# A two-layer block on one core: the first iteration written in another order on every engine

## The chip, the core and the metric

The program runs on one core of a Trainium2 chip. The metric is the device time of one execution in microseconds (us), taken as the median of several runs. The core has TensorE (PE, matrix products; its weight loads are listed as PEld), VectorE (DVE), ScalarE (ACT), GpSimd (POOL) and SyncE (SP), which here issues all DMAs. Each engine works through its own list of instructions in order, and engines wait for each other by semaphores.

## What is computed

For 8 sequences of 1024 tokens of width 128 (all float32), an attention block and a mixture-of-experts block, each behind a layer norm with modulation and gates that come from a vector `c`:

```python
mod = (_silu(L0_c) @ L0_wmod).reshape(L0_c.shape[0], 6, 1, -1)
sa, ca, ga, sb, cb, gb = (mod[:, 0], mod[:, 1], mod[:, 2], mod[:, 3], mod[:, 4], mod[:, 5])
ga = (2 * (ga >= 0) - 1) * jnp.maximum(jnp.abs(ga), 0.25)
gb = (2 * (gb >= 0) - 1) * jnp.maximum(jnp.abs(gb), 0.25)
h = _layernorm(x) * (1 + ca) + sa
x = x + ga * attn(h)      # x_norm = LN(h); Q, K = elu(.)+1; V; causal linear attention; o_w;
                          # x1 = h + attn; x1 + f2(gelu(f1(LN(x1))))
h = _layernorm(x) * (1 + cb) + sb
x = x + gb * ffn(h)       # sigmoid gate over 16 experts in 4 groups, 2 groups and 4 experts chosen;
                          # y = sum over experts of comb * w2(silu(w1 h) * w3 h), plus a shared expert
```

The causal linear attention carries a state of 64 x 128 (and a sum of keys) along the tokens of a sequence.

## The kernel before

The work goes in 8 steps. A step takes 512 tokens (`TILES` = 4 tiles of 128) of each of two sequences, called q = 0 and q = 1. Every step passes through four phases. `m` loads x, takes its statistics, normalises it into `u` and scales and shifts it with the modulation rows into `h`. `p` takes the statistics of `h`, normalises it into `u1`, transposes it, forms v, then qk, then `qT` and `kT` by exp, relu and VectorE's `p_elu`. `a` runs four attention positions (one per tile: scores, mask, sums, `a_x1`), the MLP (`f1`, gelu, `f2`), then X, its norm and the router. `c` runs the experts in pairs, 8 units and one shared unit for each q. One iteration runs four steps in different phases: `iteration(c, s, p, m)`. The first, `iteration(None, 0, 1, 2)`, has no experts yet: it does attention, MLP and router of step 0, `p` of step 1 and `m` of step 2. Ahead of it stands the setup, with `m` and `p` of step 0 and `m` of step 1.

Nothing but the code's order sets the order of work. Within an iteration each engine goes through 20 slots `n`, and at each slot the written conditions say which helpers are called. The MLP sits in slot 6 (`MLP_SLOT`). Semaphores order the engines among each other, and `chain` makes VectorE wait for its own last result.

The weights of the products with three terms (`product`, L288: high times high, low times high, high times low) have to be split on VectorE into a rounded part and a rest: `split` is a cast (L1082) and a subtraction (L1083). There are splits for f1, w1, w3, w2 and the shared expert. `sign_of` and `clamp` (L1087 to L1093) form the gates ga and gb, in columns (`modc`) and in rows (`gate_a`, 128 x 1024). `modulation_rows` (L1110, L1113) copies the modulation products out of PSUM. `s_weights` and `s_modr` tell the others that parts of this are ready. TensorE's fold (L303 to L315) multiplies v's and o's weights and the norm's biases together; it waits for all eight modulation copies.

GpSimd forms the inverse roots (`inv_std`, L765 to L771), scales and shifts u into h (L779, L783), adds the output bias (`p_hb`, L788), gates x1 and adds x (L792, L798). A norm is done half by VectorE (`normalise`, L882 to L887) and half by ScalarE (L584).

Of the kernel before, what the change touches and what calls it, by code (L numbers as in the profile page):

```python
# [27 lines left out]
P = 128  # L28
# [22 lines left out]
def layer_kernel(nc, a):  # L51
# [4 lines left out]
    with ExitStack() as ctx:  # L56
# [97 lines left out]
        y = sb("y", [P, W])  # L154
        o = sb("o", [P, 2, TILES, D])
# [62 lines left out]
        raw_w1, raw_w3, raw_w2 = X, Xo, h2T  # L218
# [25 lines left out]
        def _(sp):  # L244
# [10 lines left out]

            get(SMALL, small_in)
            load_x(xa, xa_in, 0)
# [29 lines left out]
        def _(pe):  # L287
# [34 lines left out]

            def p_transpose(p, q):
                pe.wait_ge(u1_ready, 2 * p + q + 1)
# [142 lines left out]
            def c_down(c, n, s):  # L467
# [5 lines left out]
                if n == 0 and s is None:  # L473

                    pe.wait_ge(out_ready, 2 * c)
                rows = slice(0, P) if uu < UNITS else slice(F, P)
# [25 lines left out]
            def iteration(c, s, p, m):  # L502
                for n in range(2 * ALLU + 2):
                    mlp = n == MLP_SLOT and s is not None
                    shared = n % ALLU == UNITS
                    if mlp:
                        if c is None:
                            pe.wait_ge(s_weights, 2)
# [11 lines left out]
                    if s is not None and n == 18:  # L520
                        c_up(s, 0, None)
                    if p is not None and n == (17 if c is not None else 9):
# [7 lines left out]
                    if p is not None and n == 3:  # L530
                        p_transpose(p, 0)
                        p_transpose(p, 1)
                    if s is not None and n == 7:
                        a_y2T(s, 0)
                        a_y2T(s, 1)
                    if c is not None and 1 <= n < 2 * ALLU and not mlp:
# [6 lines left out]
                    if p is not None and n == 5:  # L543
                        p_qk(p, 0)
                    if s is not None and n == 5:
                        a_transpose2(s, 0)
                        a_transpose2(s, 1)
                    if p is not None and n == 5:
                        p_qk(p, 1)
                    if p is not None and n == (2 * ALLU + 1 if c is not None else 13):  # L550
# [5 lines left out]
                    if p is not None and n == 4:  # L556
# [4 lines left out]
                    if p is not None and n == (18 if c is not None else 11):  # L561
# [14 lines left out]
        def _(act):  # L576
# [27 lines left out]

            def p_exp(p, q):
                act.wait_ge(qk_ps, 2 * p + q + 1)
                act.activation(eqk[q], psP[:, q, :], ACT.Exp, bias=bqk[:, 0:1])

            def p_relu(p, q):
                act.activation(rqk[:, q, :], psP[:, q, :], ACT.Relu, bias=bqk[:, 0:1]).then_inc(qk_relu, 1)  # L610
# [25 lines left out]
            def a_y2(s, q):  # L636
                act.wait_ge(f2_ps, 2 * FC * s + FC * q + FC)
                b = seq(s, q)
# [39 lines left out]
            for q in range(2):  # L678
                p_norm(0, q)
# [3 lines left out]
            for q in range(2):  # L683
# [625 lines left out]
```

## Time and profile before

| | us |
|---|---|
| median of 3 runs (745.27 to 748.35) | 746.67 |
| the profiled execution | 746.72 |
| its span | 744.9 |

| stretch of the span | TensorE busy | VectorE | ScalarE | GpSimd | granted clock |
|---|---|---|---|---|---|
| 0 to 48.5 us (setup, to the first position) | 27.2 | 39.1 | 16.5 | 18.9 | 0.72 |
| 48.5 to 63.2 us (positions) | 10.9 | 9.4 | 4.3 | 3.6 | 0.50 |
| 63.2 to 88.8 us (last position to X) | 20.8 | 10.9 | 11.3 | 12.0 | 0.89 |
| 88.8 to 114 us (X, its norm, router) | 13.0 | 18.4 | 11.4 | 9.3 | 0.64 |
| 114 to 197 us (an iteration with experts) | 75.6 | 59.6 | 47.0 | 46.3 | 0.96 |

Busy times are in us. The clock is the one that TensorE was granted, as a share of full speed, 2.4 GHz; half of it is 1.2 GHz. A stretch in which no engine is busy throughout is one in which the engines wait for each other in turn, and there the order of each engine's list matters.

### The profile page before, as it was taken

The page shows a single profiled execution, that of the slowest core. Times are in us where ns is not written, and L with a number is a line of the kernel's source. Part 1 is how long each engine was busy: PE and PEld are TensorE (multiplying, and loading weights), DVE is VectorE, ACT ScalarE, POOL GpSimd, SP SyncE. Part 2 cuts the span into 40 slices and gives each one's busy share as a digit, 9 for nine tenths or more (in the row PEclk, how much of TensorE's full clock was granted, in tenths as well). Part 3 has the DMA queues.
Part 4 walks back from the last instruction along what each step waited for, and adds up shares of the span by engine and source line. Part 5 has one row for each costly group of instructions (what it writes and reads, how often), then busy time and mean ns, then how long its engine had stood idle before and what let it go on. Part 6 is the DMA issues. An engine that isn't in the chain of part 4 may idle for free.

```text
span 744.9 us, 9327 instructions
## 1 busy us (share of the span) xinstructions
PE 649.2 (87%) x2952; PEld 457.5 (61%) x2952; DVE 519.6 (70%) x1533; ACT 395.9 (53%) x697; POOL 380.5 (51%) x373
## 2 busy tenths in 40 slices
PE   4666759997999889997999889997999999899996
PEld 2544446665675666665675666666675766566674
DVE  6995367649883888649883898649882887268552
ACT  2504634675547735675547735674447642564543
POOL 2714243466554764466554764466554543445453
PEclk9556958999999999999999999999999999899998
DMA  8200020000020003000020003000010002000100
GB/s 243 60 0 1 29 57 1 0 1 15 18 83 1 0 15 100 1 1 14 22 79 0 2 14 101 0 1 15 17 56 0 1 15 72 0 2 14 43 15 15
DMA packets 29649, 20.92 MB, mean 28 GB/s; under 512 B 2144, under 2 KB 27680, under 8 KB 29600
## 3 DMA queue, kind: packets, MB, share of 16 engines
q1 hardware_dynamic: 29600, 20.33, 8.7%
q8 instruction: 24, 0.39, 0.2%
q14 instruction: 25, 0.20, 0.1%
HBM read 11.93 MB, written 4.19 MB: 22 GB/s over the span
## 4 chain that ended last, share of the span: by engine, by line
PE 52%; DVE 23%; ACT 12%; POOL 7%; issue 4%; DMA 1%; SPq 0%; POOLq 0%; DVEq 0%; ACTq 0%
PE psR L407 7%; DVE un L885 5%; PE psA L290 4%; PE psA L292 3%; ACT u L584 3%; PE psA L291 3%; PE psB L290 3%; POOL hid_l L807 3%; PE psB L292 3%; PE psB L291 3%; PE psY L290 3%; DVE hid L1070 3%; PE psR L380 3%; PE psC L465 2%; PE psR L319 2%
## 5 line engine op out<-in xcount | busy, mean ns | idle before, releaser
L807 POOL TENSOR_TENSOR hid_l<-hid,hid_h 128x512 fp32r<-128x512 f32 x144 | 186.4, 1294 | 257.9 <-ACT hid_h L669 257.3
L1061 DVE TENSOR_TENSOR gu<-psB,g 128x512 f32<-128x512 f32 x128 | 87.8, 686 | 134.5 <-ACT g L662 120.2
L662 ACT ACTIVATE g<-psA 128x512 f32<-128x512 f32 x128 | 75.5, 590 | 101.2 <-PE psA L292 100.6
L669 ACT ACTIVATE hid_h<-hid 128x512 fp32r<-128x512 f32 x144 | 90.3, 627 | 67.1 <-DVE hid L1070 60.4
L1070 DVE TENSOR_TENSOR hid<-psC,gu 128x512 f32<-128x512 f32 x128 | 87.7, 685 | 7.7 <-PE psC L465 5.2
L290 PE MATMUL psY<-hid_h,w_h 128*128 128x512 f32 x144 | 64.1, 445 | 8.9 <-POOL hid_l L807 8.4
L465 PE MATMUL psC<-combT,sel 128*128 128x512 f32 x128 | 58.3, 455 | 13.1 <-DVE hid L1070 10.8
L407 PE MATMUL psR<-gf,f 128*128 128x512 f32 x128 | 63.8, 592 | 0.0
L290 PE MATMUL psA<-h_h,w_h 128*128 128x512 f32 x128 | 62.6, 489 | 0.4
L291 PE MATMUL psY<-hid_h,w_l 128*128 128x512 f32 x144 | 57.9, 402 | 0.0
L292 PE MATMUL psY<-hid_l,w_h 128*128 128x512 f32 x144 | 57.7, 400 | 0.0
L290 PE MATMUL psB<-h_h,w_h 128*128 128x512 f32 x128 | 51.7, 404 | 2.3 <-DVE gu L1061 2.3
L292 PE MATMUL psB<-h_l,w_h 128*128 128x512 f32 x128 | 51.3, 401 | 0.0
L292 PE MATMUL psA<-h_l,w_h 128*128 128x512 f32 x128 | 51.2, 400 | 0.0
L291 PE MATMUL psB<-h_h,w_l 128*128 128x512 f32 x128 | 51.2, 400 | 0.0
L291 PE MATMUL psA<-h_h,w_l 128*128 128x512 f32 x128 | 51.0, 398 | 0.0
L465 PEld LDWEIGHTS psC<-combT,sel 128*128 128x128 f32 x128 | 24.2, 189 | 36.6 <-DVE hid L1070 24.7
L584 ACT ACTIVATE u<-h,shift_h,rstd_h 128x128 f32<-128x128 f32 x64 | 26.1, 483 | 34.9 <-POOL shift_h L771 34.9
L319 PE MATMUL psR<-ident,un 128*128 128x128 f32 x128 | 20.9, 316 | 24.9 <-DVE un L885 24.9
L290 PEld LDWEIGHTS psY<-hid_h,w_h 128*128 128x128 f32 x144 | 27.8, 193 | 20.2 <-issue 16.4
L319 PEld LDWEIGHTS psR<-ident,un 128*128 128x128 f32 x128 | 16.5, 161 | 34.4 <-DVE un L885 34.4
L290 PEld LDWEIGHTS psA<-h_h,w_h 128*128 128x128 f32 x128 | 24.7, 193 | 14.8 <-issue 4.9
(210 smaller groups left out, 1486.6 us busy)
## 6 DMA issues: line engine op xcount, KB each, us to landing
xa<-in_x SPq DMA_DIRECT2D x16, 256.0 KB, 3.3
xb<-in_x SPq DMA_DIRECT2D x16, 256.0 KB, 4.3
Xo<-X SPq DMA_DIRECT2D x8, 512.0 KB, 3.2
out<-o SPq DMA_DIRECT2D x16, 256.0 KB, 2.3
X<-in_w1T SPq DMA_DIRECT2D x1, 512.0 KB, 5.4
Xo<-in_w3T SPq DMA_DIRECT2D x1, 512.0 KB, 6.2
h2T<-in_w2T SPq DMA_DIRECT2D x1, 512.0 KB, 6.2
y<-in_sel SPq DMA_DIRECT2D x1, 512.0 KB, 6.0
```

The source lines that it names most:

```text
L290: pe.matmul(out, w_h, x_h, start=start, stop=False)
L291: pe.matmul(out, w_l, x_h, start=False, stop=False)
L292: return pe.matmul(out, w_h, x_l, start=False, stop=stop)
L319: last = pe.transpose(bank[:, t * P:(t + 1) * P], src[:, t, :], ident[:, :])
L407: pe.matmul(psR[:, q, :], f2[:, j, :], gf[:, i % GF, :], start=(j == 0), stop=(j == FC - 1)).then_inc(f2_ps, 1)
L465: pe.matmul(psC[:, :], sel[:, uu, :], combT[:, q, :], start=True, stop=True).then_inc(comb_ps, 1)
L584: last = act.activation(dst[:, q, t, :], src[:, q, t, :], ACT.Identity, scale=rstd[name][:, k:k + 1], bias=shift[name][:, k:k + 1])
L662: act.activation(g[:, n % 2, :], psA[:, :], ACT.Silu).then_inc(silu_done, 1)
L669: act.activation(hid_h[rows, n % 3, :], hid[rows, n % 3, :], ACT.Copy).then_inc(hid_hi, 1)
L807: pool.tensor_tensor(hid_l[:, n % 3, :], hid[:, n % 3, :], hid_h[:, n % 3, :].bitcast(F32), ALU.subtract).then_inc(hid_lo, 1)
L1061: dve.tensor_tensor(gu[:, n % 2, :], psB[:, :], g[:, n % 2, :], ALU.mult).then_inc(gu_ready, 1)
L1070: dve.tensor_tensor(hid[:, n % 3, :], psC[:, :], gu[:, n % 2, :], ALU.mult).then_inc(hid_ready, 1)
```

## The change

All of it lies in the setup and in the first iteration. SyncE issues x of step 0 ahead of the small inputs. TensorE does qk ahead of v for step 0, into PSUM banks of their own, and transposes, v and qk of step 1 later in the iteration; kt and the scores of step 1 move behind the router's products. ScalarE loads the tables of exp and gelu by an operation on a column named `warm`, and the normalisation of x for step 2 goes between the gelus. VectorE takes the statistics of h ahead of the last modulation copies, does half of u1's norm, and moves the gates' signs and clamps and the splits of w1, w3, w2 and the shared expert from before the first positions into slot 6. GpSimd does scale and shift of step 2 in slot 7, before X's inverse root. w2 is loaded into `gu`.

```diff
@@ SyncE
-            get(SMALL, small_in)
             load_x(xa, xa_in, 0)
+            get(SMALL, small_in)
@@ TensorE, setup
+            def first_qk(q):
+                pe.wait_ge(u1T_ready, q + 1)
+                pe.matmul((psA, psB)[q][:, :], wqk[:, :], u1T[:, q, :], start=True, stop=True).then_inc(qk_ps, 1)
...
             pe.wait_ge(s_weights, 1)
             for q in range(2):
-                p_v(0, q)
+                first_qk(q)
+            pe.wait_ge(s_weights, 2)
             for q in range(2):
-                p_qk(0, q)
+                first_v(q)
@@ ScalarE
+            def tables_of(func):
+                act.activation(warm[:, :], vecs[:, 0:1], func)
...
                             a_gelu(s, i)
+                            if i in (3, 5) and c is None:
+                                m_norm(m, i // 4)
@@ GpSimd
                         if c is None:
+                            inv_std("x", m)
                             pool.wait_ge(s_modr, NSEQ // 2 + 1)
...
+                    if c is None and n == 7:
+                        for q in range(2):
+                            m_scale(m, q)
+                            m_shift(m, q)
                     if s is not None and n == 9:
                         inv_std("X", s)
@@ VectorE, setup
-            modulation_rows(NSEQ // 2 - 1)
             for q in range(2):
                 p_stats(0, q, halves=2)
-            for k in range(8):
-                m_stats(1, k)
-            aggregate("x", 1)
+            modulation_rows(NSEQ // 2 - 1)
...
+            normalise(u1, h, "h", 1).then_inc(u1_ready, 1)
...
-            split_moe(w1_h, w1_l, flat(raw_w1))
             p_v(0, 1)
-            split_moe(w3_h, w3_l, flat(raw_w3))
@@ VectorE, slots of the first iteration
+                elif n == 3:
+                    dve.wait_ge(moe_in, 16 * len(MOE))
+                    dve.tensor_copy(sel[:, :, :].rearrange("p u m -> p (u m)"), raw_sel).then_inc(s_weights, 1)
+                elif n == MLP_SLOT:
+                    sign_rows = h2T[:, :, :].rearrange("p a b -> p (a b)")
...
+                    sign_of(gate_a, sign_rows)
+                    clamp(gate_a, sign_rows).then_inc(s_modr, 1)
+                    split_moe(w1_h, w1_l, flat(raw_w1))
+                    split_moe(w3_h, w3_l, flat(raw_w3))
+                    split(w1_h[:, UNITS, :], w1_l[:, UNITS, :], raw_sh[:, 0, 0:P])
+                    split(w2_h[F:P, UNITS, :], w2_l[F:P, UNITS, :], raw_sh[F:P, 1, 0:P]).then_inc(s_weights, 1)
                     split_moe(w2_h, w2_l, raw_w2[:, :, :].rearrange("p a b -> p (a b)")).then_inc(s_weights, 1)
```

On VectorE, between the u2 differences and X. The names are out<-in without their numbers: `x` in `st_x` stands for x and for x1. Before, nothing but the statistics of x for step 2 stood there:

```order
L971 TENSOR_TENSOR u2T_l<-psR,u2T_h 128x512
L967 CAST u2T_h<-psR 128x512
L971 TENSOR_TENSOR u2T_l<-psR,u2T_h 128x512
L874 BN_STATS st_x<-xa 128x6 x8
L879 BN_AGGR mv_x<-st_x 128x2 x8
L978 TENSOR_TENSOR X<-psR,xg 128x512 x2
```

Now the list ahead of X ends with the clamp of the gate rows and ten operations that split weights:

```order
L1134 TENSOR_TENSOR modr<-modr,h2T 128x1024
L1135 SCALAR_TENSOR_TENSOR modr<-modr,h2T 128x1024
L1124 CAST w_h<-X 128x1024
L1125 TENSOR_TENSOR w_l<-X,w_h 128x1024
L1124 CAST w_h<-Xo 128x1024
L1125 TENSOR_TENSOR w_l<-Xo,w_h 128x1024
L1124 CAST w_h<-hid 128x128
L1125 TENSOR_TENSOR w_l<-hid,w_h 128x128
L1124 CAST w_h<-hid 64x128
L1125 TENSOR_TENSOR w_l<-hid,w_h 64x128
L1124 CAST w_h<-gu 128x1024
L1125 TENSOR_TENSOR w_l<-gu,w_h 128x1024
```

X follows directly behind these. The raw w1 and w3 lie in the tiles X and Xo until they are split.

On GpSimd, from the last operation of x1's root to X's root, before:

```order
L771 TENSOR_TENSOR shift_x<-negm_x,rstd_x 128x8
L792 TENSOR_TENSOR xg<-x,modr 128x512
L798 TENSOR_TENSOR xg<-xg,xb 128x512
L792 TENSOR_TENSOR xg<-x,modr 128x512
L798 TENSOR_TENSOR xg<-xg,xb 128x512
L788 TENSOR_TENSOR hb<-h,ob_row 128x512 x2
L765 TENSOR_TENSOR ve_x<-mv_x,eps 128x8
```

And now, from the end of the root of x for step 2:

```order
L807 TENSOR_TENSOR shift_x<-negm_x,rstd_x 128x8
L828 TENSOR_TENSOR xg<-x,modr 128x512
L834 TENSOR_TENSOR xg<-xg,xb 128x512
L828 TENSOR_TENSOR xg<-x,modr 128x512
L834 TENSOR_TENSOR xg<-xg,xb 128x512
L824 TENSOR_TENSOR hb<-h,ob_row 128x512 x2
L815 TENSOR_TENSOR u<-u,modr 128x512
L819 TENSOR_TENSOR h<-u,modr 128x512
L815 TENSOR_TENSOR u<-u,modr 128x512
L819 TENSOR_TENSOR h<-u,modr 128x512
L801 TENSOR_TENSOR ve_X<-mv_X,eps 128x8
```

The root of x moved ahead of the gates, and scale and shift of step 2 from behind X's root to ahead of it; the first gate (L828) waits for VectorE's clamp.

On VectorE in the setup, from the second half of h on, before:

```order
L1124 TENSOR_TENSOR h<-u,modr 128x512
L1110 COPY modr<-psY 128x3x128
L1110 COPY modr<-psP 128x3x128
L1113 TENSOR_SCALAR modr<-modr 128x128 x2
L874 BN_STATS st_h<-h 128x6 x8
L879 BN_AGGR mv_h<-st_h 128x2 x8
L874 BN_STATS st_x<-xa 128x6 x8
L879 BN_AGGR mv_x<-st_x 128x2 x8
L1133 COPY o<-psB 128x128
```

And now:

```order
L1166 TENSOR_TENSOR h<-u,modr 128x512
L915 BN_STATS st_h<-h 128x6 x8
L920 BN_AGGR mv_h<-st_h 128x2 x8
L1152 COPY modr<-psY 128x3x128
L1152 COPY modr<-psP 128x3x128
L1155 TENSOR_SCALAR modr<-modr 128x128 x2
L1174 COPY o<-psB 128x128
```

The two copies, for which TensorE's fold waits, stand behind the statistics of h, and the statistics of x for step 1 are no longer between them and the copy that waits for the fold.

## Rows read from the trace of the kernel before

**Rows 1.** Windows: stretch, its length, busy us of each engine, clock, DMA.

```profile
88.80:114.00 25.20, 12.95 (x55) 10.08 (x55) 18.44 (x79) 11.41 (x22) 9.34 (x9) 0.64 0.20 63
114.00:197.00 83.00, 75.58 (x345) 52.61 (x345) 59.55 (x172) 46.97 (x84) 46.27 (x45) 0.96 0.01 4
```

**Rows 2.** Timeline of SyncE: start, us, queue, line, DMA.

```profile
2.13 0.43 SPq L254 DMA_DIRECT2D f1b<-in_f1b  x1
```

**Rows 3.** Windows of 1 us (the last number: GB/s), the start.

```profile
6.00:7.00 1.00, 0.95 (x2) 0.68 (x3) 0.27 (x2) 0.00 (x0) 0.00 (x0) 1.00 1.08 306
```

**Rows 4.** Timeline of ScalarE: start, us, operation, [idle before, released by].

```profile
4.97 0.21 ACT L578 ACTIVATE silu_c<-cT 128x8 f32<-128x8 f32 x1 [2.96 <-DMA f1b<-in_f1b]
...
38.30 0.69 ACT L607 ACTIVATE u<-psP,bqk 128x512 f32<-128x512 f32 x1 [3.63 <-PE psP L338]
...
42.42 0.60 ACT L614 ACTIVATE kt<-psP 128x512 f32<-128x512 f32 x1 [2.86 <-PE psP L343]
...
96.11 1.65 ACT L584 ACTIVATE un<-X,shift_X,rstd_X 128x128 f32<-128x128 f32 x4 [2.76 <-POOL shift_X L771]
```

**Rows 5.** Timeline of VectorE, up to x1's statistics.

```profile
6.74 1.77 DVE L874 BATCH_NORM_STATS2 st_x<-xa 128x6 f32<-128x128 f32 x8 [0.83 <-DMA xa<-in_x]
...
33.36 2.17 DVE L1083 TENSOR_TENSOR w_l<-X,w_h 128x1024 fp32r<-128x1024 f32 x1
...
41.25 0.69 DVE L1087 TENSOR_SCALAR un<-modr 128x1024 f32<-128x1024 f32 x1
...
46.10 1.21 DVE L1092 TENSOR_TENSOR modr<-modr,un 128x1024 f32<-128x1024 f32 x1
...
48.49 0.28 DVE L939 TENSOR_TENSOR state<-state,psR 128x129 f32<-128x129 f32 x1
...
52.65 0.28 DVE L939 TENSOR_TENSOR state<-state,psR 128x129 f32<-128x129 f32 x1
...
54.98 1.23 DVE L1083 TENSOR_TENSOR w_l<-h2T,w_h 128x1024 fp32r<-128x1024 f32 x1
...
56.53 0.29 DVE L939 TENSOR_TENSOR state<-state,psR 128x129 f32<-128x129 f32 x1
...
63.23 0.29 DVE L939 TENSOR_TENSOR state<-state,psR 128x129 f32<-128x129 f32 x1 [4.98 <-PE psR L383]
...
65.06 0.64 DVE L879 BATCH_NORM_AGGREGATE mv_x<-st_x 128x2 f32<-128x6 f32 x8
```

**Rows 6.** Timeline of GpSimd, scale and shift of step 1.

```profile
32.74 1.71 POOL L779 TENSOR_TENSOR u<-u,modr 128x512 f32<-128x512 f32 x1
34.53 2.13 POOL L783 TENSOR_TENSOR h<-u,modr 128x512 f32<-128x512 f32 x1
```

**Rows 7.** Timeline of TensorE: first and last of the fold, and the gate.

```profile
17.38 1.81 PE L303 MATMUL psA<-silu_c,xg 128*128 128x8 f32 x8 [3.65 <-DVE modr L1110]
...
19.89 1.85 PE L310 MATMUL psY<-vecs,g 128*128 128x1 f32 x8
...
101.73 3.60 PE L422 MATMUL psR<-gate_w,h2T 128*128 128x16 f32 x16
```

**Rows 8.** Timeline of VectorE, from the norm of x1 to mv_X.

```profile
67.77 3.15 DVE L885 TENSOR_SCALAR un<-x,mv_x,rstd_x 128x128 f32<-128x128 f32 x4 [0.86 <-POOL rstd_x L768]
72.29 0.69 DVE L971 TENSOR_TENSOR u2T_l<-psR,u2T_h 128x512 fp32r<-128x512 f32 x1 [1.38 <-ACT u2T_h L627]
...
88.79 0.69 DVE L978 TENSOR_TENSOR X<-psR,xg 128x512 f32<-128x512 f32 x1 [12.26 <-PE psR L412]
...
92.16 0.64 DVE L879 BATCH_NORM_AGGREGATE mv_X<-st_X 128x2 f32<-128x6 f32 x8
```

**Rows 9.** Chain of waits, in order of time: start, us, what.

```profile
114.60 0.63 PE psR L374 x4
...
120.83 0.37 PE psR L374 x4
...
125.42 0.37 PE psR L374 x4
```

More of the change, by code:

```diff
@@ L529, in iteration @@
                         a_scores(None, s, n + 1)
-                    if p is not None and n == 3:
+                    if p is not None and n == (3 if c is not None else 4):
                         p_transpose(p, 0)
@@ L555, in iteration @@
                         a_sums(s, n)
-                    if p is not None and n == 4:
+                    if p is not None and n == 4 and c is not None:
                         p_v(p, 0)
@@ L560, in iteration @@
                         c_yT(c, 0)
-                    if p is not None and n == (18 if c is not None else 11):
+                    if p is not None and n == 18:
                         a_scores(c, p, 0)
@@ L677, in _ @@
                 m_norm(0, q)
-            for q in range(2):
-                p_norm(0, q)
+            tables_of(ACT.Exp)
+            p_norm(0, 0)
             for q in range(2):
@@ L682, in _ @@
             act.wait_ge(s_weights, 1)
-            for q in range(2):
-                m_norm(1, q)
             for k in range(2):
@@ L720, in iteration @@
                         p_u1T(p, 1)
+                        if c is None:
+                            tables_of(ACT.Gelu)
                     if c is not None and n == 4:
@@ L726, in iteration @@
                         a_u2hi(s)
-                    if p is not None and n == 5:
+                    if p is not None and n == (5 if c is not None else 7):
                         p_exp(p, 0)
@@ L743, in iteration @@
                         a_tanh(s)
-                    if p is not None and n == (17 if c is not None else 10):
+                    if p is not None and n == 17:
                         p_kt(p)
@@ L1146, in _ @@
             dve.tensor_scalar(wv[:, :], wvo, vecs[:, LN1W:LN1W + 1], None, ALU.mult).then_inc(s_weights, 1)
+            for k in range(8):
+                m_stats(1, k)
+            aggregate("x", 1)
             def split_moe(hi, lo, src):
@@ L1153, in _ @@
             split(f1_h[:, :, :].rearrange("p a b -> p (a b)"), f1_l[:, :, :].rearrange("p a b -> p (a b)"), raw_f1[:, 0, :])
-            chain(dve.tensor_scalar(modc[:, CB, :], modc[:, CB, :], 1.0, None, ALU.add))
-            for gate in (GA, GB):
-                sign_of(modc[:, gate, :], rank[:, 0:NSEQ])
-                chain(clamp(modc[:, gate, :], rank[:, 0:NSEQ]))
-            chain(dve.tensor_scalar(gaf2b[:, :], modc[:, GA, :], vecs[:, F2B:F2B + 1], None, ALU.mult))
+            gate_a = modr[:, ROW_GA, :, :].rearrange("p b d -> p (b d)")
@@ L1244, in iteration @@
                         p_stats(m, 0)
-                    if p is not None and n == (18 if c is not None else 12):
+                    if p is not None and n == 18:
                         a_mask(p, 0)
```

109 lines of the change are left out of this document (71 added, 38 removed).

## The prediction

> **What bounds the kernel now.** I read the windows first. From 114 us on TensorE is busy for nine tenths of the time at a granted clock of 0.96, and the diff leaves that part alone. In the last stretch of the first iteration it is not so: 12.95 us of TensorE in 25.2 us, VectorE 18.44 us [rows 1]. So the question is when the next iteration starts, and I follow the first one along the chain of waits and the timelines of the engines. Three things are to be seen. VectorE works through setup (splits of weights, signs and clamps of gate rows) while TensorE waits for it, so that the first attention position begins at 48.49 us though its inputs could be ready sooner [rows 5]. Then a position costs 3.88 us (52.65 to 56.53 [rows 5]). Then comes the MLP, where VectorE idles for 12.26 us before it is next used, for X [rows 8]. The change fills that idle stretch with the setup. What it gains before the stretch is clear; what it pays in it decides.
>
> The profiled execution took 746.72 us (span 744.9 us), the median is 746.67 us, so the sum against the one holds for the other.
>
> **The start.** x is now issued ahead of the four small inputs. The last small one was issued at 2.13 us [rows 2] and released ScalarE at 4.97 us [rows 4], 2.84 us later. It now stands behind the two issues of x, 0.98 us: 5.95 us at the earliest. At the latest it also waits until the 0.52 MB of x have flowed, at 0.306 MB per us [rows 3] 1.7 us: 6.7 us. VectorE can't profit from an early x, because its copy of silu_c still stands ahead of the statistics of x; that copy ended 0.93 us after the input landed, the statistics began at 6.74 us [rows 5]. So the landing that changes nothing is 5.8 us; I take 6.4 us, less 0.16 us for a wait on x that goes: **0.4 us lost**, bounds 0.1 gained and 0.9 lost. The statistics of h move ahead of the last two modulation copies, but must still wait for GpSimd's half of h: 0.15 us gained.
>
> **The fold of weights.** TensorE's fold began at 17.38 us, on the last modulation copy, and ended at 21.74 us [rows 7]: 4.36 us. The copies now come after h's statistics, so the fold runs from 21.15 to 25.5 us, and VectorE, which had statistics of x to do before, stands still for 4 us. Then the three copies, wqk and the second half of u1 (four operations of 0.3 us, GpSimd idle) end at 28.05 us. The transposes start 2.2 us later than before.
>
> **First attention.** From there the new order gains. Exp's table is loaded and qk comes before v: the two exps start at 31.2 and 32.4 us, where the second had started at 38.30 us [rows 4], late because VectorE split w1 in between (its subtraction alone 2.17 us [rows 5]). The four elu operations end at 35.6 us, the copy of kt starts at 36.8 instead of 42.42 us [rows 4], and the masks wait for no setup: the first position reaches VectorE at 42.2 instead of 48.49 us [rows 5], 6.3 us earlier.
>
> **Four positions.** Before, three steps from one to the next took 4.16, 3.88 and 6.70 us, since setup, a split of w2 and a norm stood between [rows 5]. Now all fit in 3.88 us. mv_x1 is ready 9.3 us earlier, at 56.4 instead of 65.70 us [rows 5]. The cast of sel (0.5 us) holds GpSimd's inverse root back. The norm before the MLP took 3.15 us for four operations, beside gating on GpSimd [rows 8]; now GpSimd is waiting, and 1.15 us do. ScalarE's half then ends last. VectorE's first u2 difference comes at 61.65 us instead of 72.29 us [rows 8]: **10.6 us ahead**. Gelu's table load lies in a gap of ScalarE and gains nothing more, since MLP time is no longer what ends last.
>
> **The MLP window on VectorE.** From 61.65 us it has: three operations on u2, 1.97; statistics of x for step 2, 2.27; v of step 1, 1.3; the chain on modc, nine operations of 0.2 us with their waits, and gaf2b, 2.0; the signs of the rows, 1.45, and their clamps, 2.4 [rows 5]. That is 11.4 us, and releases GpSimd at 73.05 us. Then ten operations split w1, w3, the shared weights and w2.
>
> What those ten cost is the main choice. Alone, a large one takes 1.23 us for its subtraction [rows 5] and 0.68 for its cast, and all ten 7.0 us. But GpSimd now has ten operations of 1.26 us in a row at the same moment: gates, mixes, hb, and the scale and shift of step 2, which before stood after X. The rows show how the two get on. At 33.36 us VectorE's subtraction took 2.17 us; it could only run once GpSimd's operation, begun 32.74, had ended at 34.45, and from then it took 1.08 us. GpSimd's next began at 34.53 us, lost exactly until 35.53 and took 2.13 us instead of 1.26 [rows 5, 6]. So they take turns, one operation each: GpSimd holds 1.13 us, a large cast 0.53, a large subtraction 1.08, a small one about 0.1. Nine of GpSimd's (10.2 us), ten of VectorE's (5.25 us): **15.5 us** instead of 7.0. The splits end at 88.6 us.
>
> The Trainium skill (SBUF — State Buffer, the practical consequences under the port table) says that VectorE's fast modes and its operations with two SBUF inputs share a port pair with GpSimd under an exclusive lock, and that whichever comes second fully blocks. By that rule the splits cost what the turns cost; without it, their 7.0 us alone. The trace agrees, to 0.05 us, in [rows 5, 6].
>
> **X and what follows.** X, until now released by TensorE at 88.79 us [rows 8], waits for VectorE's splits: its two halves end at 89.9 us, mv_X at 92.15 instead of 92.80 us [rows 8]. Of 10.6 us only 0.65 are left. GpSimd is free by then. Two elu operations beside its root instead of four save 0.4 us, and the norm of X takes 1.15 instead of 3.2 us, since u and h of step 2 are done already; ScalarE's half (it began at 96.11 us [rows 4]) now ends last, at 96.7 us. The gate's matmuls start at 98.6 instead of 101.73 us [rows 7], 3.1 us earlier. Behind them kt, two score products and one mask move in, all beside the routing's 5.9 us or the transposes. **Sum: 3.0 us gained, 743.7 us.**
>
> **Rivals.**
> *More is won.* VectorE and GpSimd disturb each other less than at 33 us, the splits take 7.0 us. Then X is done at 81.4 us, but GpSimd's ten operations (13 us from 73.05) end at 86.1 and its root at 88.2 us, the gate's matmuls start at 92.2 us: 9.5 us gained, 737.2 us. For it: the split of w2 at 54.98 us ran at 1.23 us [rows 5]. Against it: GpSimd was idle then. 0.12; a start or fold quicker by a microsecond than I have it would also pass the bound, so faster has more than this.
>
> *Less is won.* GpSimd wins the first turn at 73 us (1.1 us) and the small inputs land at 6.7 us: 745 us. 0.2, inside the same class.
>
> *Slower than before, by TensorE's clock.* In the first iteration's last stretch the granted clock is 0.64 on the mean, from there on 0.96 [rows 1]. The first MoE unit at the low level took 6.23 us (114.60 to 120.83), the next 4.59 us [rows 9]: 1.64 us each. After the change TensorE, by the sum above, is idle from about 79 us, when y2 is transposed and qk done, to about 96 us. If the clock, one of 1.2 and 2.4 GHz, rises later within the second iteration, each further unit costs 1.64 us; two undo the gain, and with five the time is 746.7 - 3.0 + 8.2 = 751.9 us. Against it: it was at the low level for most of that stretch before too, and the same work precedes the rise. 0.06.
>
> *The change doesn't do what it says:* for x it doesn't (above, in the sum).
>
> **How the numbers follow.** Forecast 743.7 us at 0.62, more won 0.12, less won 0.2, slower 0.06. A measurement here can tell about 0.5% (3.7 us) from no change. The forecast's own range is 741.5 to 745.5 us, and the bound of 743.0 lies inside it, so a third of its chance counts as faster. That gives faster 0.34, same 0.59, slower 0.07. To hold eight in ten: from 738.5, near the rival that wins more, to 746.5 us, which takes in less won.
>
> **What would show it.** Small inputs at about 6.4 us. VectorE idle for 4 us before the copy of wvo. First position at 42 us, u2's first difference at 62 us. In the MLP window: the subtractions of the splits at over 2 us each, GpSimd's gates at over 1.26, X released not by TensorE but by VectorE's own queue at about 88.6 us. The gate's matmuls at 98.6 us. I am wrong if the splits end before 84 us (more is won), if the gate starts after 101 us, or if the clock after 114 us is below 0.96.

## The result

| | us | against before |
|---|---|---|
| before, median of 7 runs (743.90 to 748.35) | 746.15 | |
| after, median of 7 runs (740.50 to 743.61) | 741.58 | 0.9943, 95% interval 0.9931 to 0.9955 |
| the profiled execution of after | 741.58 (span 739.7) | |

The change gains 4.3 us by the ratio (0.0057 x 746) and 4.6 by the medians. The forecast was 3.0 us, 743.7, and the range held the time. The bound of 0.5% is passed narrowly, so of the three classes "faster" came out (0.34), not the likeliest one, "same" (0.59). The interval reaches to both sides of the bound, so the runs don't decide between the two.

The last stretch of the first iteration and what follows it, by the windows of the changed kernel, as in [rows 1]:

```profile
88.80:114.00 25.20, 15.46 (x64) 11.76 (x65) 15.89 (x84) 7.73 (x13) 6.50 (x9) 0.57 0.22 62
111.00:197.00 86.00, 78.47 (x361) 54.59 (x360) 61.78 (x176) 48.89 (x86) 47.43 (x46) 0.96 0.01 4
```

The stretch with experts runs as before, at a clock of 0.96; it begins earlier. VectorE in the changed kernel, timeline (start, us, operation, [idle before, released by]), as in [rows 5, 8]:

```profile
7.26 1.64 DVE L915 BATCH_NORM_STATS2 st_x<-xa 128x6 f32<-128x128 f32 x8
...
25.78 0.29 DVE L1174 COPY o<-psB 128x128 f32<-128x128 f32 x1 [4.22 <-PE psY L311]
...
26.94 1.11 DVE L926 TENSOR_SCALAR u<-h,mv_h,rstd_h 128x128 f32<-128x128 f32 x4
...
41.43 0.29 DVE L981 TENSOR_TENSOR state<-state,psR 128x129 f32<-128x129 f32 x1 [1.66 <-PE psR L395]
...
53.11 0.29 DVE L981 TENSOR_TENSOR state<-state,psR 128x129 f32<-128x129 f32 x1 [2.17 <-PE psR L395]
...
58.00 1.11 DVE L926 TENSOR_SCALAR un<-x,mv_x,rstd_x 128x128 f32<-128x128 f32 x4 [1.85 <-POOL rstd_x L804]
60.60 0.69 DVE L1013 TENSOR_TENSOR u2T_l<-psR,u2T_h 128x512 fp32r<-128x512 f32 x1 [1.49 <-ACT u2T_h L657]
...
72.45 2.17 DVE L1125 TENSOR_TENSOR w_l<-X,w_h 128x1024 fp32r<-128x1024 f32 x1
74.55 1.75 DVE L1124 CAST w_h<-Xo 128x1024 fp32r<-128x1024 f32 x1
76.34 2.17 DVE L1125 TENSOR_TENSOR w_l<-Xo,w_h 128x1024 fp32r<-128x1024 f32 x1
78.44 1.28 DVE L1124 CAST w_h<-hid 128x128 fp32r<-128x128 f32 x1
79.75 1.25 DVE L1125 TENSOR_TENSOR w_l<-hid,w_h 128x128 fp32r<-128x128 f32 x1
...
87.36 1.27 DVE L1020 TENSOR_TENSOR X<-psR,xg 128x512 f32<-128x512 f32 x2
...
90.22 0.64 DVE L920 BATCH_NORM_AGGREGATE mv_X<-st_X 128x2 f32<-128x6 f32 x8
...
93.75 1.11 DVE L926 TENSOR_SCALAR un<-X,mv_X,rstd_X 128x128 f32<-128x128 f32 x4 [1.54 <-POOL rstd_X L804]
```

Read down: a wait of 4.22 us for the fold; the first position 7.06 us earlier than before, the fourth 10.12 us (53.11 against 63.23), u2's first difference 11.69 us. Then the splits, of which even one of 128x128 takes 1.25 us. X has no releaser in brackets: it was held by the work ahead of it on VectorE. Of the 11.7 us 1.4 are left when X starts. GpSimd in the changed kernel over the same stretch (the rows that answer to [rows 6]):

```profile
71.90 1.65 POOL L828 TENSOR_TENSOR xg<-x,modr 128x512 f32<-128x512 f32 x1 [4.67 <-DVE modr L1135]
73.63 2.13 POOL L834 TENSOR_TENSOR xg<-xg,xb 128x512 f32<-128x512 f32 x1
75.72 1.71 POOL L828 TENSOR_TENSOR xg<-x,modr 128x512 f32<-128x512 f32 x1
77.51 2.13 POOL L834 TENSOR_TENSOR xg<-xg,xb 128x512 f32<-128x512 f32 x1
```

ScalarE and TensorE of the changed kernel, timelines, as in [rows 4, 7]:

```profile
6.41 0.21 ACT L601 ACTIVATE silu_c<-cT 128x8 f32<-128x8 f32 x1 [4.39 <-DMA f1b<-in_f1b]
...
32.15 0.69 ACT L633 ACTIVATE u<-psA,bqk 128x512 f32<-128x512 f32 x1 [1.44 <-PE psA L327]
...
33.52 0.69 ACT L633 ACTIVATE u<-psB,bqk 128x512 f32<-128x512 f32 x1
...
37.05 0.60 ACT L644 ACTIVATE kt<-psP 128x512 f32<-128x512 f32 x1 [0.73 <-PE psP L355]
```

```profile
33.32 1.05 PE L332 MATMUL psC<-wv,u1T 128*128 128x128 f32 x8
...
39.59 0.95 PE L392 MATMUL psR<-v,scT 128*128 128x129 f32 x4
...
97.87 3.60 PE L434 MATMUL psR<-gate_w,h2T 128*128 128x16 f32 x16 [0.87 <-ACT h2T L677]
```

The gate's matmuls start 3.86 us earlier. The chain of waits of the changed kernel at the first units of the second iteration, as in [rows 9]:

```profile
111.22 0.63 PE psR L386 x4
...
118.05 0.57 PE psR L386 x4
```

The first unit starts 3.4 us earlier, the second only 2.8 us: the first took 6.83 us instead of 6.23. From there to the last iteration the two profiles stay 2.7 to 3.0 us apart in most places (copies of X at 284.63 against 287.31 us and at 614.97 against 618.01), and the spans end 5.2 us apart.

### The profile page after: what moved, and what is told of

It is laid out like the page before. It is cut to its first block, busy times and chain, and to the rows that moved or that the text cites. A ratio compares the mean times of both kernels' runs of the same rounds, so it can differ in the third digit from the quotient of the medians.

```text
span 739.7 us, 9331 instructions
## 1 busy us (share of the span) xinstructions
PE 641.7 (87%) x2952; PEld 451.7 (61%) x2952; DVE 521.5 (70%) x1537; ACT 396.2 (54%) x696; POOL 382.6 (52%) x373
## 4 chain that ended last, share of the span: by engine, by line
PE 52%; DVE 24%; ACT 12%; POOL 6%; issue 4%; DMA 0%; SPq 0%; POOLq 0%; DVEq 0%; ACTq 0%
PE psR L419 7%; DVE un L926 4%; PE psA L291 4%; PE psR L392 3%; POOL hid_l L843 3%; PE psB L291 3%; PE psA L293 3%; PE psA L292 3%; PE psB L293 3%; PE psB L292 3%; DVE hid L1112 3%; PE psY L291 3%; PE psC L477 3%; ACT u L607 2%; PE psY L293 2%
## 5 line engine op out<-in xcount | busy, mean ns | idle before, releaser
L320 PE MATMUL psR<-ident,un 128*128 128x128 f32 x128 | 19.3, 296 | 37.8 <-DVE un L926 37.5
L320 PEld LDWEIGHTS psR<-ident,un 128*128 128x128 f32 x128 | 14.7, 149 | 47.6 <-DVE un L926 46.8
L607 ACT ACTIVATE u<-h,shift_h,rstd_h 128x128 f32<-128x128 f32 x60 | 24.6, 483 | 31.6 <-POOL shift_h L807 31.6
```

Of the source, the lines that this page charges most:

```text
L320: last = pe.transpose(bank[:, t * P:(t + 1) * P], src[:, t, :], ident[:, :])
L607: last = act.activation(dst[:, q, t, :], src[:, q, t, :], ACT.Identity, scale=rstd[name][:, k:k + 1], bias=shift[name][:, k:k + 1])
```

## Experiments

Time alone tells these kernels apart poorly: a ratio has an interval of about 0.0013 to each side, 1 us, and a difference of two ratios one of about 1.4 us. A second yardstick is much finer: the time from the fourth attention position (VectorE's last state update) to the gate's first matmul. It is 44.76 us in the changed kernel, and in the five other profiles of kernels that leave this stretch alone it is 44.78 to 44.83. (Before, 38.50, 39.54 and, delayed, 38.54: there the MLP on TensorE, and so its clock, lies in the stretch, and two profiles of one kernel differ by 1.04 us.) The position that it starts from is less steady. Five profiles have the setup of the changed kernel (its own two, gates wait, late splits, scale and shift back): their first position comes between 41.33 and 41.93 us, their fourth between 51.93 and 53.61. Distances ahead of the fourth position are to be read against that. "At 746.15" below is the ratio times that median.

| kernel | fourth position | gate | between | ratio to before | at 746.15 |
|---|---|---|---|---|---|
| before | 63.23 | 101.73 | 38.50 | | 746.15 |
| before, second profile | 63.23 | 102.77 | 39.54 | | |
| before, delayed | 65.79 | 104.33 | 38.54 | 1.0030 | 748.4 |
| after | 53.11 | 97.87 | 44.76 | 0.9943 | 741.9 |
| after, second profile | 51.93 | 96.71 | 44.78 | | |
| gates wait for splits | 53.54 | 98.73 | 45.19 | 0.9965 | 743.5 |
| late splits | 53.53 | 94.51 | 40.98 | 0.9910 | 739.4 |
| scale and shift back | 53.61 | 97.41 | 43.80 | 0.9943 | 741.9 |
| fold first | 51.08 | 95.86 | 44.78 | 0.9929 | 740.9 |
| small inputs first | 53.23 | 98.06 | 44.83 | 0.9950 | 742.4 |
| no tables ahead | 55.45 | 100.27 | 44.82 | 0.9982 | 744.8 |
| after, delayed | 57.07 | 101.85 | 44.78 | 1.0006 | 746.6 |
| four edits | 50.12 | 88.66 | 38.54 | 0.9862 | 735.9 |
| work in the gaps | 50.73 | 85.54 | 34.81 | 0.9795 | 730.9 |

My theory was that two things set the result: turns between VectorE's splits and GpSimd's ten operations, and X behind the splits. The rivals were that the splits are slow for another reason, or that nobody waits for them.

### GpSimd's gates wait for all splits

```diff
                             pool.wait_ge(s_modr, NSEQ // 2 + 1)
+                            pool.wait_ge(s_weights, 6)
```

> The changed kernel with one wait added: GpSimd's gates of x1 also wait for all of VectorE's splits, so that the two engines' long operations don't stand side by side. Theory (turns): the ten splits take 7.0 instead of 15.6 us, from 71.7 to about 78.8 us, with subtractions at 1.23 instead of 2.17 us; GpSimd's ten operations start at 78.8 and take 1.26 us each where VectorE is idle; X is done at about 84.7 and mv_X at 87 us, but GpSimd's list ends only at 92 us, and the gate's matmuls start at 98.0 us: 741.6 us, within 0.5 us of the changed kernel. Rival (the splits are slow for a reason of their own, as their operands' tiles or sizes): they take 15.6 us still, and the gate's matmuls start 7 to 8 us later: 749 us.

Measured: 0.9965 (0.9950 to 0.9979), 1.6 us slower than the change, just over what two ratios can tell apart, where the theory had no difference. VectorE and GpSimd, timeline of this kernel:

```profile
72.91 1.22 DVE L1126 TENSOR_TENSOR w_l<-X,w_h 128x1024 fp32r<-128x1024 f32 x1
...
76.17 0.29 DVE L1126 TENSOR_TENSOR w_l<-hid,w_h 128x128 fp32r<-128x128 f32 x1
...
77.78 1.23 DVE L1126 TENSOR_TENSOR w_l<-gu,w_h 128x1024 fp32r<-128x1024 f32 x1
```

```profile
79.14 1.26 POOL L828 TENSOR_TENSOR xg<-x,modr 128x512 f32<-128x512 f32 x1 [11.48 <-issue]
```

All ten splits take 6.8 us, from 72.19 to 79.0, against 15.6. So their slowness comes from GpSimd's operations beside them. The gain is eaten by GpSimd, whose list now starts at 79.14 us: the gate comes 0.43 us later by the yardstick. What else makes up the 1.6 us isn't settled. Taking turns costs VectorE 8.8 us, but not the pair of engines: in turns both lists are done after 16.8 us (71.74 to 88.56), one behind the other after 20.4 us (72.19 to 92.60).

The Trainium skill (SBUF — State Buffer, Who interferes with whom) states that a VectorE instruction with two SBUF inputs contends with a GpSimd instruction that reads SBUF, and that a fast-mode one and GpSimd block each other fully. By that rule the subtraction of 128x128, which takes 0.29 us alone, costs what is left of GpSimd's turn; the trace agrees, with 1.25 us at 79.75 us.

### The shared splits and w2's behind the gate's products

```diff
-                    split_moe(w3_h, w3_l, flat(raw_w3))
+                    split_moe(w3_h, w3_l, flat(raw_w3)).then_inc(s_weights, 1)
+                elif n == 12:
                     split(w1_h[:, UNITS, :], w1_l[:, UNITS, :], raw_sh[:, 0, 0:P])
-                    split(w2_h[F:P, UNITS, :], w2_l[F:P, UNITS, :], raw_sh[F:P, 1, 0:P]).then_inc(s_weights, 1)
+                    split(w2_h[F:P, UNITS, :], w2_l[F:P, UNITS, :], raw_sh[F:P, 1, 0:P])
...
                         a_h2hi(s, 0)
+                        if c is None:
+                            rest_of_setup(n)
```

> The changed kernel, but VectorE does the six smaller or later splits (both shared weights, w2) in slot 12, behind its half of the high part of h2, where it waits for the gate's products. Theory (turns: VectorE's splits and GpSimd's ten operations take turns, one each, and the splits are what X waits for): with only the four large splits of w1 and w3 ahead of X, these end at about 78.5 to 79 us, X's halves at 80.4, mv_X at 82.7; GpSimd's ten operations end at 87.5, so X's root starts there, and ends at 89.5 instead of 93.7 us; the gate's matmuls start about 4 us earlier than 97.87 us. About 4 us gained: 737.5 us. Rival (X is waited for by nobody, or the w2 split in slot 12 holds up the router): X's root gives the same, but the split of w2 (2.9 us on VectorE in slot 12) delays the routing, 0 to 1 us gained: 741 us.

Measured: 0.9910 (0.9896 to 0.9924), 2.5 us faster than the change, and by the yardstick 3.78 us of the 4 expected; the difference between the two isn't settled. VectorE, timeline of this kernel:

```profile
78.88 0.68 DVE L1020 TENSOR_TENSOR X<-psR,xg 128x512 f32<-128x512 f32 x1
80.18 0.69 DVE L1020 TENSOR_TENSOR X<-psR,xg 128x512 f32<-128x512 f32 x1 [0.63 <-POOL xg L834]
...
90.38 1.11 DVE L926 TENSOR_SCALAR un<-X,mv_X,rstd_X 128x128 f32<-128x128 f32 x4 [4.43 <-POOL rstd_X L804]
```

X is done 7.8 us earlier (80.87 against 88.63), and now GpSimd's root is awaited for 4.43 us, since its list ends at 88.4. The theory stands, at its second step as well: what is late next is GpSimd. The rival's delay of the router didn't come: the router's first operation on VectorE (L1052) starts 3.94 us behind the gate, as against 3.95 in the changed kernel.

### Scale and shift of step 2 back behind X's root

```diff
-                    if c is None and n == 7:
-                        for q in range(2):
-                            m_scale(m, q)
-                            m_shift(m, q)
...
-                    if m is not None and n == 10 and c is not None:
+                    if m is not None and n == 10:
```

(slots 11 to 13 likewise)

> The changed kernel with one part undone: GpSimd scales and shifts step 2 in slots 10 to 13, behind X's root, instead of ahead of it. Theory (turns): the list of splits meets four operations fewer on GpSimd, so the last four splits run with one turn or none, the splits end at about 84.7 instead of 87.4 us and mv_X is done 2.7 us earlier; but the norm of X, four operations beside scale and shift, takes 3.2 instead of 1.1 us again: 0.7 to 0.8 us gained, 740.8 us. Rival (scale and shift were no partner of the splits, whose end is set by the gates and hb): splits end at 87.4 us, norm 2 us longer, 743.6 us.

Measured: 0.9943 (0.9926 to 0.9960), no difference in time; by the yardstick 0.96 us gained. VectorE, timeline:

```profile
83.81 1.23 DVE L1121 TENSOR_TENSOR w_l<-gu,w_h 128x1024 fp32r<-128x1024 f32 x1
84.96 1.28 DVE L1016 TENSOR_TENSOR X<-psR,xg 128x512 f32<-128x512 f32 x2
...
91.35 3.16 DVE L922 TENSOR_SCALAR un<-X,mv_X,rstd_X 128x128 f32<-128x128 f32 x4 [1.54 <-POOL rstd_X L804]
```

Both halves of the theory are in these rows: the last splits have no partner (1.23 us against 2.17 for w2's subtraction) and X comes 2.4 us earlier, and the norm of X takes 3.16 instead of 1.11 us. This part of the change is worth nothing or costs a little; an interval of 1.4 us can't show 0.96.

### The last modulation copies ahead of the statistics of h

```diff
+            modulation_rows(NSEQ // 2 - 1)
             for q in range(2):
                 p_stats(0, q, halves=2)
-            modulation_rows(NSEQ // 2 - 1)
```

> The changed kernel with one part undone: the last modulation copies stand ahead of the statistics of h again on VectorE. Theory (the fold waits for these copies): VectorE's 4.2 us of waiting for TensorE's fold goes, the fold ends about 3.5 us earlier, the second half of u1 is ready at about 25.5 instead of 28.05 us, the first attention position comes at about 39 instead of 41.4 us, but from the MLP on part is given back: X waits for the splits, which start when u2 and what is behind it are done, 2.2 us earlier. 2.2 us gained: 739.4 us. Rival (the order of the statistics pays for itself: GpSimd forms the root of h from them, and u1 waits for that root, not for the fold): u1 ends where it ends now, 0 us gained, 741.6 us, or 0.5 slower.

Measured: 0.9929 (0.9916 to 0.9941), 1.0 us faster than the change, and the interval doesn't exclude nothing. VectorE copies wvo at 22.18 instead of 25.78 us, the first position comes at 39.39 instead of 41.43, the gate at 95.86 instead of 97.87, and the third iteration's copy of X 3.4 us earlier (281.27 against 284.63). At the gate that is 2.0 of the 2.2 us expected against the first profile of the changed kernel, but only 0.85 against the second (96.71 us). The first position is the better place to read it: it lies 1.9 to 2.5 us ahead of those of all five profiles with the other order. In its profile the last stretch took 77.3 instead of 76.3 us, of which below. The new place of the statistics is a loss of about 2 us at the first position; that it comes out as 1.0 in the median isn't settled.

### Small inputs first

```diff
+            get(SMALL, small_in)
             load_x(xa, xa_in, 0)
-            get(SMALL, small_in)
```

> The changed kernel with one part undone: SyncE issues the four small inputs ahead of x again. Theory: the small inputs release ScalarE at 5.0 instead of 6.4 us, but VectorE waits for x then, so the statistics of x begin 0.5 us earlier (6.7 instead of 7.26 us) and all the rest with them: 0.4 us gained, 741.2 us. Rival (x first is a gain, since x is what the statistics wait for): 0.5 us lost, 742.1 us.

Measured: 0.9950 (0.9935 to 0.9966), the same as the change within the interval. silu_c starts at 5.21 instead of 6.41 us, the statistics of x at 6.42 instead of 7.26, the copy of wvo at 25.07 instead of 25.78. So 0.7 us are gained there; yet the first position comes at 41.55, 0.1 us later. TensorE, timeline of this kernel, to be set beside the row at 39.59 us above:

```profile
39.44 1.23 PE L392 MATMUL psR<-v,scT 128*128 128x129 f32 x4
```

The same four products took 0.95 us in the changed kernel. There the mean clock from 35 to 40 us is 0.99, here 0.81: TensorE works without a gap from 27.4 us here and from 28.1 there, through the transposes, qk and v. Its products take half their time from about 31.5 us here and 33 there (the second qk 1.11 us against 1.65). It then waits for kT and kt between short products, and is back at 1.2 GHz ahead of the first position's products here, among them there. In this pair of profiles the clock takes what the start gains. It is one pair: the second profile of the changed kernel, below, has the high level through the whole first position and into the second, and 41.55 us lies among the 41.33 to 41.93 us of the five profiles with x first. What the runs show is that 0.7 us at the fold can't be found again at the first position.

### No tables ahead

```diff
-            tables_of(ACT.Exp)
...
-                        if c is None:
-                            tables_of(ACT.Gelu)
```

> The changed kernel without the two operations on the column that load ScalarE's tables ahead. Theory: the exp table (1.28 us) is loaded when the first product of q and k is there at 32 us and moves the first position by up to 1.3 us; the gelu table (1.28 us) moves the MLP, which ends well ahead of the splits. Of the 1.3 us at the first position all is handed on to the start of the splits: 1.3 us lost, 742.9 us. Rival (both loads lie in waits of ScalarE anyway, since u1's product comes after the fold): 0, 741.6 us.

Measured: 0.9982 (0.9970 to 0.9994), 2.9 us slower than the change, more than either theory had. ScalarE, timeline:

```profile
32.20 1.28 ACT L633 ACT_TABLE_LOAD   x1 [1.42 <-PE psA L327]
33.49 0.69 ACT L633 ACTIVATE u<-psA,bqk 128x512 f32<-128x512 f32 x1
...
65.49 1.28 ACT L663 ACT_TABLE_LOAD   x1 [2.57 <-PE psA L293]
```

The exp load is in the path, with its 1.28 us. The first position is 2.33 us later all the same: kt was held back by the load, TensorE did little from 35 to 40 us (1.32 of 5 us busy, against 2.62), and the products of the first position ran at the low level (1.23 us again for the row shown above, and 0.70 instead of 0.44 for the one ahead of it). Against the other profiles with the same setup it is 1.8 to 2.4 us later. That the idle time is the reason for the low level isn't shown. The gelu load costs nothing, 44.82 us by the yardstick.

### Delays: is the rest of the gain a matter of where the program stands in time?

At the end of the first two profiles the distance is 5.2 us and not the 2.7 to 3.0 of the middle. The last two copies of X lie 77.35 us apart before and 76.33 after. Both kernels were delayed, and both were profiled again.

```diff
-            dve.memset(parts[:, :, :], 0.0)
+            chain(dve.memset(parts[:, :, :], 0.0))
             dve.memset(state[:, :], 0.0).then_inc(state_ready, 1)
             dve.wait_ge(s_silu, 1)
+            for _ in range(3):
+                chain(dve.memset(parts[:, :, :], 0.0))
```

> The changed kernel with four idle memsets chained behind each other on VectorE in the setup, ahead of the copy of silu_c, some 2.9 us more, so that all that follows stands where it stood before the change to within 0.5 us; the order of the first iteration is that of the changed kernel. Theory A (the part of the gain that shows only in the last 110 us, 1.6 us of the 4.3, belongs to how the program stands in time to the clock's low stretches): first position of the second iteration at 116.8 us, as before 117.3, and the low stretches as before, 745.5 us. Theory B (that part belongs to the order of the first iteration, or to nothing but the luck of the run): 741.6 + 2.9 = 744.5 us, and the last 110 us as in the changed kernel.

> The kernel before the change, with the four idle memsets chained on VectorE in the setup that the delayed changed kernel had; there they moved everything by 3.9 us and cost 4.7 us. Theory A (the last 110 us of the kernel before are slower by 1 to 1.6 us because of where they stand in time): moved by about 4 us, they lose the low stretch between 635 and 650 us in some runs, the runs spread into a faster and a slower group as the changed kernel's do, and it costs less than the shift: 745.6 + 4 - 1.5 = 748 us. Theory B (the order of the first iteration leaves the clock in another state, wherever it stands): it costs the whole shift, 749.6 us, and the granted clock stays near 0.94 in all runs.

> The kernel before, unchanged, for a second profile. If the low stretch of the clock between 635 and 650 us belongs to this kernel, it stands there again, and the last copy of X (695.36 us in the first profile) comes 77.3 us after the one ahead of it. If it is the luck of a run, it may be 76.3 us this time.

> The changed kernel, unchanged, for a second profile. If the first profile shows what belongs to it, the last copy of X comes 76.3 us after the one ahead of it, and the second iteration's first two positions stand 6.8 us apart (111.15 and 117.98 us in the first profile). If the clock's rise at 118 us was the luck of a run, they may stand 5.8 to 6.3 us apart.

Measured: the delayed changed kernel 1.0006 (0.9995 to 1.0018), 4.7 us more for a shift of 4.0 at the fourth position (each memset costs 1.2 us with its wait, not the 0.9 that I had counted). The delayed kernel before 1.0030 (1.0021 to 1.0040), 2.2 us for 2.56. Neither gives back what theory A wanted: the kernel before moved by only 2.56 us, for which A has a cost of about 1.1. The second profiles decide it. Windows of the kernel before, first and second profile:

```profile
635.00:650.00 15.00, 13.48 (x44) 9.82 (x45) 4.73 (x7) 8.56 (x15) 7.36 (x6) 0.77 0.00 0
...
635.00:650.00 15.00, 11.08 (x45) 7.56 (x45) 5.33 (x9) 8.87 (x15) 8.77 (x8) 1.00 0.00 0
```

and the chains of waits of the two second profiles, before and after:

```profile
116.49 0.63 PE psR L374 x4
...
122.56 0.37 PE psR L374 x4
```

```profile
110.44 0.63 PE psR L386 x4
...
116.97 0.37 PE psR L386 x4
```

In the first profile of before the clock of 635 to 650 us was 0.77, now it is 1.00, and the last two copies lie 75.76 us apart. Over all profiles of both families that distance is 75.8 to 77.4 us, with either value in each. It is chance. So is part of the distance at 115 us: the first profiles have it at 3.4, the second ones at 6.05 us, and in these it stays at 5.5 us to the end. TensorE, the same products in the two profiles of before:

```profile
70.97 1.09 PE L319 MATMUL psR<-ident,un 128*128 128x128 f32 x8 [3.52 <-DVE un L885]
...
70.97 1.97 PE L319 MATMUL psR<-ident,un 128*128 128x128 f32 x8 [3.22 <-DVE un L885]
```

So the 1 us in which they differ at the gate is TensorE's clock: u2's first difference came at 72.29 and 72.75, X at 88.79 and 89.81 us. Behind the gate another 0.85 us is added in the same way, by the transposes of `parts` (1.10 against 1.97 us). The changed kernel has its own: in its second profile the gate comes 1.16 us earlier, and 1.08 us of that stem from one step, from the first position to the second, which ran at the high level. VectorE, second profile:

```profile
41.33 0.29 DVE L981 TENSOR_TENSOR state<-state,psR 128x129 f32<-128x129 f32 x1 [1.11 <-PE psR L395]
...
44.14 0.29 DVE L981 TENSOR_TENSOR state<-state,psR 128x129 f32<-128x129 f32 x1
```

That step took 2.81 us, against 3.89 in the first profile. Spans are 744.9 and 744.4 us before, 739.7 and 738.9 after.

The Trainium skill (TensorE: Matmul & The Clock Gate, What's actually happening) states that how many of a kernel's matmuls run at the low level varies from run to run. The trace agrees: the same eight transposes of before took 1.09 us in one profile and 1.97 in the other, and after a fourth position at 63.23 us in both, the gate comes at 101.73 or 102.77.

### Four edits together, and then the work in the gaps

The first kernel takes small inputs first, fold first, late splits and scale and shift back together.

> Four edits at once on the changed kernel: small inputs ahead of x, the last modulation copies ahead of the statistics of h, the shared splits and that of w2 in slot 12, and GpSimd's scale and shift of step 2 back in slots 10 to 13 behind X's root. Theory: 0.4 + 2.2 + 4 us of the single edits, and 2 more, as GpSimd's list ahead of X's root is then shorter by four operations (5 us) and X's splits by four turns; the norm of X beside scale and shift costs 2 us more. 8 to 9 us gained: 733 us. Rival (the gains overlap: each shortens the same path from the MLP to the gate, which then goes by TensorE's own products of the MLP): about 4 us, 737.5 us.

Measured: 0.9862 (0.9847 to 0.9876), 6.0 us faster than the change; the theory had 8 to 9, the rival 4. From the fourth position to the gate the gain is 6.22 us, more than the two single edits there have together (3.78 + 0.96), since each took away the other's next wait. The setup gives 3.0 us (50.12 against 53.11), where 2.6 were expected. Behind the gate 0.9 us are lost again, by what the rival of the late splits named: VectorE's elu operations on q and k, now beside GpSimd's shift, took 1.67 and 1.64 us, so the splits in slot 12 ended late, and the router's first operation follows 4.87 us behind the gate instead of 3.95:

```profile
93.53 0.22 DVE L1048 TENSOR_SCALAR score<-th 128x128 f32<-128x128 f32 x1
```

The profile is 8.0 us ahead of the changed kernel's at its end; the profiled execution was the fastest of four, 1.3 us under their median, which is 6.0 to 6.8 us ahead.

The second kernel adds this (the first line stands ahead of the iterations; GpSimd's first scale moves to slot 9 besides):

```diff
+            sign_of(gate_a, sign_rows)
...
-                    sign_of(gate_a, sign_rows)
...
-                    split_moe(w1_h, w1_l, flat(raw_w1))
-                    split_moe(w3_h, w3_l, flat(raw_w3)).then_inc(s_weights, 1)
...
+                    if c is None and n == TILES - 1:
+                        dve.wait_ge(moe_in, 16 * len(MOE))
+                        split_moe(w1_h, w1_l, flat(raw_w1))
...
+                    if c is None and n == 5:
+                        split_moe(w3_h, w3_l, flat(raw_w3))
```

> The kernel with four edits at once, and on top of it the work ahead of X taken out of the MLP window: w1 is split in the 2.2 us that VectorE waits ahead of the fourth position, w3 in the 1.5 us that it waits for the high part of u2 (0.4 us more than the gap), the signs of the gate rows in the wait ahead of the first position; GpSimd scales the first half of step 2 ahead of X's root. Theory (what stands between the MLP and X on VectorE and its turns with GpSimd set the end): the clamp ends about 67 instead of 68.8 us, GpSimd's gates take 1.26 us each, and X goes by TensorE's y at about 73 to 74.5 us, so mv_X is done at 76.6 instead of 79.7 us: 3 us gained against the four edits, about 732 us. Rival (the gaps are not free: GpSimd's scale beside the signs and the late low part of u2 hold TensorE back): 0 to 1 us gained, 734 to 735 us.

Measured: 731.15 us, 0.9795 (0.9778 to 0.9813): 15 us faster than before and 11 us faster than the change. VectorE, timeline:

```profile
49.19 1.23 DVE L1123 TENSOR_TENSOR w_l<-X,w_h 128x1024 fp32r<-128x1024 f32 x1
...
57.38 1.22 DVE L1123 TENSOR_TENSOR w_l<-Xo,w_h 128x1024 fp32r<-128x1024 f32 x1
...
74.05 0.69 DVE L1018 TENSOR_TENSOR X<-psR,xg 128x512 f32<-128x512 f32 x1 [5.69 <-PE psR L424]
```

Both large subtractions run at 1.2 us, since GpSimd is idle there, and X is again released by TensorE, for which VectorE waits 5.69 us. The yardstick gives 3.73 us more, of which up to 1 us may be the clock, since TensorE's MLP lies in the stretch as before. Ahead of the fourth position the signs cost 0.6 us: they take 1.40 and 1.64 us instead of 0.69 each beside GpSimd's shift and scale.

## Why the prediction was right, and where it was off

**Start.** Small inputs at 6.4 us: 6.41. The statistics of x 0.5 us later: 7.26 against 6.74, forecast 0.4. What the sum then does with it failed: it hands the loss on to the first position, and the run with small inputs first, 0.7 us ahead at the fold, has that position at 41.55 us, no earlier.

**Fold.** A wait of 4 us: 4.22. The second half of u1 ends at 28.05 us: 26.94 and 1.11, to the hundredth.

**First attention.** Exps at 31.2 and 32.4 us: 32.15 and 33.52, a microsecond late. From the second exp to kt the sum had 4.4 us, and it took 3.5. So the first position came at 41.43, ahead of the forecast 42.2. From kt to the position the sum had 5.4 us (36.8 to 42.2), and it took 4.4. These two terms and the exps' start were mis-sized. Half of the last microsecond is the clock, at the high level for the first sums (0.44 and 0.95 us, where the next position has 0.70 and 1.23). That kt came within 0.25 us is two errors of opposite sign.

**Positions.** 3.88 us each: 3.89, 3.89, 3.90 (in the second profile the first of them took 2.81, at the high level, which the sum had no term for). u2 at 61.65 us: 60.60, of which 0.8 came from the first position.

**The MLP window.** Splits 15.5 us: 15.6, from 71.7 to 87.4. GpSimd released at 73.05: 71.90, carried on from above. That this time is turns of one operation each is what the run with waiting gates shows. The prediction says that the rows agree with the lock to 0.05 us. They don't agree so well: its two shares, 1.08 and 1.13 us, are 0.15 and 0.13 us under what the operations take alone (1.23 and 1.26). X by VectorE's own queue at 88.6: 87.36.

**X.** Norm 1.15 us: 1.11. Gate 98.6: 97.87, the same 0.7 us early. Gain there 3.1: 3.86.

**The sum.** I took what is gained at the gate as what is gained in the end. In the first pair of profiles the clock's later rise in the second iteration took 0.6 us of it back (6.83 instead of 6.23 us for the first unit), which is the slower rival's mechanism, at a small size. Both ways of reading, 3.86 and 6.06 us at the gate in the two pairs, bracket the measured 4.3. So the gain was forecast as 3.0 and is 4.3, and the step that was off is the sum's assumption that one profile of before stands for its median at 114 us. Its second profile was 1.9 us later there, and the sum carried no term for that. How the remaining 1.3 us divide between this and the mis-sized terms (0.7 us at the gate) isn't settled.

**Rivals.** More won (737.2 us): its condition, splits in 7 us, did not occur, and could not: with GpSimd at work the splits take turns, and made to run alone they took 6.8 us but pushed GpSimd's list behind them, and the gate came 0.43 us later instead of earlier. Less won (745 us): neither of its two parts happened, the first cast of the splits (0.68 us at 71.74) was not held up. Slower by the clock: five further low units didn't come.

## What to carry to other kernels

Work moved into an engine's idle stretch isn't free if another engine works in that stretch on the same SBUF ports: price it in turns, and a tiny operation as a whole turn. Put it where the partner idles as well, and behind what others wait for; here that shortened the stretch from the fourth position to the gate from 44.76 to 34.81 us, and with two edits in the setup the kernel is 11 us faster than the change, which itself gained 4.3. A split put behind what others wait for can still hold up what comes next, as the router shows. To judge an edit of a microsecond, measure between two events that it encloses in the trace: that yardstick repeated to 0.07 us where medians of the same kernels left more than 1 us open. It does so only in a stretch that TensorE's clock has no part in, and it takes a second profile of the same kernel to know.

## What the runs showed of the hardware that I had not expected

A gain of 0.7 us ahead of a burst of TensorE can be gone behind it: in one pair of profiles, with v's products at 32.07 instead of 33.32 us, the products of the first position ran at 1.2 GHz, and it was 0.1 us later. With the table load of 1.28 us in the path, its products ran at 1.2 GHz too, and it was 2.33 us later. The two profiles of one kernel differ by up to 1.9 us at the same instruction (114.53 and 116.42 us), where single products show both levels, and by 1.6 us in the length of the same last stretch (77.35 and 75.76 us), where the granted clock of 635 to 650 us was 0.77 and 1.00. VectorE and GpSimd in turns finished both lists sooner, after 16.8 us, than one behind the other, after 20.4 us.
